# An early-fusion layer on eight cores: the second image's patches get a buffer and a signal of their own, and the start of the program is put in another order

**Profiler page.** One profiled execution on the slowest core, in us unless ns is written; L12 is line 12 of the kernel. 1 busy time (PEld: TensorE's weight loads), 2 busy tenths in 40 slices (PEclk: granted clock), 3 DMA queues, 4 the chain that ended last, 5 costly groups with the idle time before them and its releaser, 6 DMA issues.

```text
span 727.4 us, 13110 instructions; the slowest of 8 cores (721.8 to 727.4 us)
## 1 busy us (share of the span) xinstructions
PE 672.9 (93%) x4736; PEld 616.3 (85%) x4736; DVE 503.3 (69%) x929; ACT 452.1 (62%) x1071; POOL 335.5 (46%) x261
## 2 busy tenths in 40 slices
PE   3688999999999899899999999999999999999980
PEld 2366877887877677799999999999999999999970
DVE  2477476467447636243778898889988899888757
ACT  2363760664287263223687878878788787887562
POOL 0321402121120200202777878778787787878315
PEclk9797999999999889956999999999999999999995
DMA  9900002100200170172847655675557755585103
GB/s 227 263 5 1 0 1 70 67 1 1 101 1 1 40 252 1 55 250 85 303 136 260 218 173 171 222 258 206 176 166 239 245 202 175 171 274 158 48 15 123
DMA packets 25218, 97.54 MB, mean 134 GB/s; under 512 B 3250, under 2 KB 3378, under 8 KB 21826
## 3 DMA queue, kind: packets, MB, share of 16 engines
q1 hardware_dynamic: 25154, 96.71, 40.8%
HBM read 89.98 MB, written 6.72 MB: 133 GB/s over the span
## 4 chain that ended last, share of the span: by engine, by line
PE 54%; DVE 2%; ACT 1%; issue 0%; DVEq 0%
PE ps L1139 25%; PE ps L1152 14%; PE ps L1173 13%; PE ps L1171 1%; DVE out_stats L1485 0%; PE ps L1202 0%; DVE tv_pool L1495 0%; DVE tv L1502 0%; PE ps L1189 0%; ACT sums L1269 0%; DVE products L1509 0%; ACT tv_pool L1257 0%; DVE tv L1509 0%; PE ps L1109 0%; DVE shifts L1480 0%
## 5 line engine op out<-in xcount | busy, mean ns | idle before, releaser
L1354 POOL TENSOR_TENSOR sums<-sums,products 128x512 f32<-128x512 f32 x210 | 273.6, 1330 | 110.3 <-ACT products L1298 97.9
L1139 PE MATMUL ps<-gates,tv 128*128 128x64 f32 x1536 | 192.1, 281 | 0.3 <-DVE ge L1388 0.3
L1139 PEld LDWEIGHTS ps<-gates,tv 128*128 128x128 f32 x1536 | 191.3, 201 | 0.9 <-issue 0.4
L1298 ACT ACTIVATE products<-tv_pool,pool_gates 128x256 f32<-128x256 f32 x420 | 187.7, 506 | 0.3 <-POOL sums L1354 0.3
L1228 ACT CAST w<-ps 128x512 fp32r<-128x512 f32 x98 | 57.5, 587 | 100.2 <-DVE ps L1415 98.0
L1173 PE MATMUL ps<-hid,w 128*128 128x274 f32 x768 | 112.7, 293 | 0.0
L1173 PEld LDWEIGHTS ps<-hid,w 128*128 128x128 f32 x768 | 102.2, 189 | 0.0
L1420 DVE TENSOR_TENSOR w<-ps,w 128x512 fp32r<-128x512 f32 x98 | 67.3, 687 | 24.1 <-ACT w L1228 23.3
L1438 DVE TENSOR_TENSOR acc<-ps,acc 128x546 f32<-128x546 f32 x120 | 83.4, 715 | 0.1
L1415 DVE TENSOR_TENSOR ps<-ps,base 128x512 f32<-128x512 f32 x98 | 67.5, 689 | 17.0 <-PE ps L1139 16.7
L323 POOL TENSOR_TENSOR h<-h,norm_bias 98x512 f32<-98x512 f32 (+1 forms) x12 | 15.0, 1283 | 136.8 <-DVE rows L756 136.8
(11 more groups left out here) (165 smaller groups left out, 925.9 us busy)
## 6 DMA issues: line engine op xcount, KB each, us to landing
tv<-tv_W SPq DMA_DIRECT2D x90, 512.0 KB, 7.4
tv_pool<-tv_W_pool SPq DMA_DIRECT2D x16, 1024.0 KB, 6.7
base<-shared_W SPq DMA_DIRECT2D x16, 512.0 KB, 6.1
raw_patches<-x SPq DMA_DIRECT2D x4, 588.0 KB, 5.3
x_scratch<-xT SPq DMA_DIRECT2D x2, 1096.0 KB, 6.1
x<-x_scratch SPq DMA_DIRECT2D x2, 1096.0 KB, 13.3
v<-w_qkv SPq DMA_DIRECT2D x2, 1024.0 KB, 15.5
tv<-tv_W SPq DMA_DIRECT2D x1, 2048.0 KB, 11.5
```

The lines of the kernel that those rows point to most:

```text
L1139: m = pe.matmul(in_bank(c, k)[:, :, n * STRIPE:(n + 1) * STRIPE], lhs, gates[:], start=True, stop=True)
L1298: nc.scalar.activation(products[:, n // 2 % PRODUCTS, k], tv_pool[tc % 2][:, e], ACT.Copy, scale=pool_gates[:, 2 * pair + k, e:e + 1]).the ...
L1354: nc.gpsimd.tensor_tensor(total, total, products[:, m % PRODUCTS], ALU.add).then_inc(pooled, 1)
```

**Starting point.**

| quantity | value |
|---|---|
| median of three runs | 730.71 us |
| the profiled execution | 729.2 us |
| its span, slowest core (all cores 721.8 to 727.4) | 727.4 us |
| busy PE / DVE / ACT / POOL | 672.9 / 503.3 / 452.1 / 335.5 us |
| granted TensorE clock, mean of the eight cores | 0.943 to 0.947 |
| longest waits of PE before 330 us | 9.7 us for the first weights' high part, 6.3 us for `norm_bias` |

**Reference program.**

```python
h = einsum("bsk,ek->bse", patches, tok_w) + tok_b          # k = 768, e = 512
h = concatenate([h, txt], axis=1)                          # 196 + 77 rows
xn = layernorm(h)
q, v = split(xn @ W_qkv)                                   # 8 heads of 64
a, bmax = norm of q per head, largest norm of a row of xn
attn = softmax(100 * -(|q_t|^2 + |q_s|^2 - 2 q_t.q_s) / (a * bmax + 1e-10))
h = h + (attn @ v) @ W_proj + b_proj
xn = layernorm(h)
g = (relu(xn @ gfc1_w.T + gfc1_b) @ gfc2_w.T + gfc2_b).mean(tokens)
W1m = W1 + einsum("be,efd->bfd", g, tv_W1)                 # b1, W2, b2 likewise
lng = ln_g + 0.03 * (tv_ln_g - ln_g).sum(axis=0)           # lnb likewise
out = relu(xn @ W1m.T + b1m) @ W2m.T + b2m
h = h + layernorm(xn + out) * lng + lnb
```

**Change tried.**

- `raw_second` (in `rows[1]`) receives image 1's patches right after the token weights, under `second_ld`; GpSimd splits them into `second_parts`, which lies in `wg`. Token products of image 1 read from there.
- `rows_ld` now counts four loads. The task vectors' norm rows have `tv_norms_ld` and are issued from ScalarE's queue, the token bias has `tok_bias_ld`. `load_txt(1, 1)` and the load of the gate weights change places.
- The token products of image 0 go by halves of the weights' rows, both tiles for the first half, then both for the second. Seven fp32 products of the identity come ahead of them.
- On TensorE the sums of the norms come after the transposes of image 0; the wait for `norms_dve` stands before the query chunk that writes one of their banks.
- ScalarE: square root of image 0's variance right after the split of the query weights; the split of the projection weights after the high parts of image 0, that of the gate weights after the turned queries. VectorE: statistics of image 0 before the low part of the query weights, the merge of the norms after the low parts of image 0. GpSimd's low part of the value weights waits for image 0's normed rows.

```diff
+        second = wg[:].rearrange("p a b c -> p (a b c)")[:, 0:2 * KC * NPATCH]
+        second_parts = second.rearrange("p (r k n) -> p r k n", r=2, k=KC)
+        raw_second = rows[1][:].rearrange("p a b -> p (a b)")[:, 0:KC * NPATCH].rearrange("p (k n) -> p k n", k=KC)
...
-        ROWS = 16 * 7
+        ROWS = 16 * 4
...
@@ sync
                 load_weights(TOK1)
-                for dst, src in ((tv_gain, tv_ln_g), (tv_bias, tv_ln_b), (gate_bias[:], gfc1_b)):
-                    sp.dma_start(dst, src).then_inc(rows_ld, 16)
+                sp.dma_start(raw_second, x[1]).then_inc(second_ld, 16)
...
                 load_txt(0, 0)
-                sp.dma_start(tok_bias[:], tok_b.partition_broadcast(P)).then_inc(rows_ld, 16)
+                sp.dma_start(tok_bias[:], tok_b.partition_broadcast(P)).then_inc(tok_bias_ld, 16)
                 load_weights(Q)
                 load_weights(V)
-                for dst, src in ((proj_bias, b_proj), (norm_gain, ln_g), (norm_bias, ln_b)):
+                for dst, src in ((norm_gain, ln_g), (norm_bias, ln_b), (proj_bias, b_proj)):
                     sp.dma_start(dst[:], src.partition_broadcast(P)).then_inc(rows_ld, 16)
-                load_patches(1)
+                sp.dma_start(gate_bias[:], gfc1_b).then_inc(rows_ld, 16)
                 load_weights(PROJ)
+                load_txt(1, 1)
                 load_weights(GATE)
-                load_txt(1, 1)
...
@@ gpsimd
+                pool.wait_ge(second_ld, 16)
+                nc.gpsimd.tensor_copy(second_parts[:, 0], raw_second).then_inc(second_high, 1)
+                pool.wait_ge(second_high, 1)
+                nc.gpsimd.tensor_tensor(second_parts[:, 1], raw_second, second_parts[:, 0].bitcast(F32),
+                                        ALU.subtract).then_inc(second_split, 1)
                 pool.wait_ge(v_high, 1)
+                pool.wait_ge(x1_ready[0], NT)
                 nc.gpsimd.tensor_tensor(wv[:, 1], raw_v, wv[:, 0].bitcast(F32), ALU.subtract).then_inc(v_low, 1)
...
@@ tensor
+                def first_tokens():
+                    pe.wait_ge(patch_split, 1)
+                    for half_of in range(2):
+                        for r, (wk, xk) in enumerate(((0, 0), (0, 1), (1, 0))):
+                            pe.wait_ge(w_low if wk else w_high, half_of + 1)
+                            for t, (at, n) in enumerate(TILES[0:2]):
+                                for kc in range(half_of * KH, half_of * KH + KH):
+                                    m = pe.matmul(ps[0:n, tok_banks(0, 0)[t], :], patches[:, xk, kc, at:at + n], tok_wT[:, wk, kc, :],
+                                                  start=(r + kc == 0), stop=(r == 2 and kc == KC - 1))
+                                if half_of == 1 and r == 2:
+                                    m.then_inc(tok_mm[0], 1)
...
                     for k in range(HP2):
+                        if i + p == 0 and QT_BANKS[k] in NORM_BANKS:
+                            pe.wait_ge(norms_dve, 2)
                         columns_out(ps[:, QT_BANKS[k], 0:SE], wq, p, k).then_inc(qT_mm[p], 1)
...
                 pe.wait_ge(id_ready, 3)
-                tokens(0, 0)
-
-                pe.wait_ge(rows_ld, ROWS)
+                for _ in range(EARLY):
+                    pe.matmul(ps[:, WARM_BANK, :], ident[:], ident[:].unsqueeze(1).to_broadcast([P, 4, P]), start=True, stop=True)
+                first_tokens()
+                tokens(0, 1)
+                turn_rows(0, 0, x1_ready, x1T_mm, X1T_BANKS)
+
+                pe.wait_ge(tv_norms_ld, 32)
                 pe.matmul(ps[:, NORM_BANKS[0], :], ones[0:E, :], tv_gain, start=True, stop=True)
                 pe.matmul(ps[:, NORM_BANKS[1], :], ones[0:E, :], tv_bias, start=True, stop=True).then_inc(sums_mm, 1)
-                tokens(0, 1)
-                turn_rows(0, 0, x1_ready, x1T_mm, X1T_BANKS)
-
-                pe.wait_ge(norms_dve, 2)
                 queries(0, 0)
...
@@ scalar
+                act.wait_ge(id_ready, 2)
+                nc.scalar.activation(std[1][:], ones[:, 0:NT], ACT.Sqrt)
+                for dst, src in ((tv_gain, tv_ln_g), (tv_bias, tv_ln_b)):
+                    nc.scalar.dma_start(dst, src).then_inc(tv_norms_ld, 16)
                 act.wait_ge(patch_ld, 16)
                 nc.scalar.copy(patches[:, 0], raw_patches[:]).then_inc(patch_high, 1)
                 for n in (TOK0, TOK1, Q):
                     split_high(n)
+                root_of_variance(0, 0, var1, std1)
                 act.wait_ge(w_ld[V], 16)
                 nc.scalar.copy(wv[:, 0], raw_v).then_inc(v_high, 1)
-                act.wait_ge(patch_ld, 32)
-                for t in range(2):
-                    act.wait_ge(tok_mm[0], t + 1)
-                    at, n = TILES[t]
-                    nc.scalar.copy(patches[:, 0, :, at:at + n], raw_patches[:, :, at:at + n]).then_inc(patch_high, 1)
-                root_of_variance(0, 0, var1, std1)
-                split_high(PROJ)
-                split_high(GATE)
                 act.wait_ge(xT_free[0], 1)
                 high_part(0, 0, x1T_mm, x1T_high, X1T_BANKS)
+                split_high(PROJ)
                 turned_queries(0, 0, range(HP2))
+                act.wait_ge(tok_mm[1], 2)
+                split_high(GATE)
...
@@ vector
-                for n in (TOK0, TOK1, Q):
+                for n in (TOK0, TOK1):
                     split_low(n)
-                for t in range(2):
-                    dve.wait_ge(patch_high, t + 2)
...
-                dve.wait_ge(rows_ld, ROWS)
+                dve.wait_ge(tok_bias_ld, 16)
                 token_statistics(0, 0)
+                split_low(Q)
                 first_norm(0, 0)
-                merge_norms()
                 low_part(0, 0, x1T_high, x1T_low, X1T_BANKS)
+                dve.wait_ge(rows_ld, ROWS)
+                dve.wait_ge(second_split, 1)
+                merge_norms()
                 token_statistics(0, 1)
                 low_queries(0, 0)
```

More of the change, by code:

```diff
@@ L173, in prepare_and_attend @@
         rows_ld, gfc2_ld, id_ready, sums_mm, norms_dve = sem("rows_ld"), sem("gfc2_ld"), sem("id_ready"), sem("sums_mm"), sem("norms_dve")
-        ROWS = 16 * 7
+        tv_norms_ld, tok_bias_ld = sem("tv_norms_ld"), sem("tok_bias_ld")
+        second_ld, second_high, second_split = sem("second_ld"), sem("second_high"), sem("second_split")
+        ROWS = 16 * 4
         patch_ld, patch_high, patch_split = sem("patch_ld"), sem("patch_high"), sem("patch_split")
@@ L205, in gate_banks @@
             return [2, 3, 4, 1] if 2 * i + p + 2 == B else [2, 3, 4, 5]
-        WARM_BANK = 0
+        WARM_BANK, EARLY = 0, 7
         PV_BANKS = [2, 3, 4]
@@ L236, in load_patches @@
                     if n:
-                        sp.wait_ge(patch_split, n + (n > 1))
+                        sp.wait_ge(patch_split, n - 1)
                     sp.dma_start(raw_patches[:], x[n]).then_inc(patch_ld, 16)
@@ L299, in split_patches @@
                 def split_patches(n):
-                    pool.wait_ge(patch_ld, 16 * n + 16)
-                    pool.wait_ge(tok_mm[(n - 1) % 2], 2 * ((n - 1) // 2) + 2)
+                    pool.wait_ge(patch_ld, 16 * n)
+                    pool.wait_ge(tok_mm[0], 2 * (n - 1))
                     nc.gpsimd.tensor_copy(patches[:, 0], raw_patches[:]).then_inc(patch_high, 1)
-                    pool.wait_ge(patch_high, n + 2)
+                    pool.wait_ge(patch_high, n)
                     nc.gpsimd.tensor_tensor(patches[:, 1], raw_patches[:], patches[:, 0].bitcast(F32),
@@ L383, in tokens @@
                                 pe.wait_ge(v_copied[1 - p], NT * before[1] + 1)
-                        pe.wait_ge(patch_split, t + 2 if (i, p) == (0, 1) else 2 * i + p + 1 + (2 * i + p > 0))
+                        if (i, p) == (0, 1):
+                            pe.wait_ge(second_split, 1)
+                        else:
+                            pe.wait_ge(patch_split, max(2 * i + p, 1))
+                        parts = second_parts if (i, p) == (0, 1) else patches[:]
                         at, n = TILES[t]
-                        first = before is None and p == 0 and t == 0
                         for r, (wk, xk) in enumerate(PARTS):
                             for kc in range(KC):
-                                if first and kc % KH == 0 and r < 2:
-                                    pe.wait_ge(w_high if r == 0 else w_low, kc // KH + 1)
-                                m = pe.matmul(ps[0:n, tok_banks(i, p)[t], :], patches[:, xk, kc, at:at + n], tok_wT[:, wk, kc, :],
+                                m = pe.matmul(ps[0:n, tok_banks(i, p)[t], :], parts[:, xk, kc, at:at + n], tok_wT[:, wk, kc, :],
                                               start=(r + kc == 0), stop=(r == 2 and kc == KC - 1))
@@ L862, in _ @@
                 dve.tensor_tensor(patches[:, 1], raw_patches[:], patches[:, 0].bitcast(F32), ALU.subtract).then_inc(patch_split, 1)
-                for n in (TOK0, TOK1, Q):
```

(15 more changed lines are left out.)

**Predicted.** TensorE was taken not to bound the first 45 us but nearly all the rest. Queries gain 12.7 us, about one is given back, leaving 11.5: 730.7 less 11.5 is 719.2 us, range 715.5 to 723.5.

**After the run.** Change in run time: -1.2%.

The changed kernel took 722.74 us (median of four runs, 722.02 to 723.49) against 731.36 us of the kernel before on the same chip. The ratio is 0.9883, 95% interval 0.9862 to 0.9903, which is 8.6 us less.

A forecast was written before the change was run, and what follows sets the result against it.

The forecast's parts named there:

- Queries 12.7 us earlier: Before the first queries: removing TensorE's idle stretch lets queries start at about 33 us instead of 45.7, 12.7 us won.
- The 36 products were put at 10 us: Image 1's token products: they follow image 0's at once, from about 20 us to about 30.
- The early products cost nothing: Start of TensorE: the seven early products run while TensorE would wait anyway; no separate gain or cost in us.
- The give-back of 1.2 us before the values: Queries to values: VectorE's merge delays low queries to about 38.5 and values to about 42.5, leaving 11.5 us.
- the forecast took as overlapping: Before the turned queries: ScalarE's projection split costs about the same time as VectorE's merge and overlaps with it.
- What is won shifts everything behind it, to the end: After the first queries: TensorE is nearly always busy, 126.9 of 130 us, so the remaining 11.5 us reach the end.
- The other side: Long feed-forward stretch: four per cent less granted clock over 330 us costs 13 us, about 732 us; slower has chance 0.03.

**Why the prediction was right, and where it was not.**

**The main cause.** The kernel became 8.6 us faster (722.7 against 731.4) because the stretch between the token products of image 0 and of image 1, in which TensorE mostly stood still, is gone. In the mean of the cores it lasted 6.4 us: 2.7 of waiting for the last of seven row loads (6.3 on the slowest core), 2.6 of norm sums, which now run just ahead of the queries, and 1.1 of waiting for image 1's split patches. Together with image 0's products, which end 3.4 us earlier, this lets image 1's token products start at 19.5 us instead of 29.4. With no stop ahead of them they also take 8.5 us instead of 10.7, and the queries start at 30.8 instead of 42.6. Both waits had to go. With everything changed but the load of these patches put back behind the row loads, the kernel took 735.0 us against 730.0 of the kernel before in the same job (ratio 1.0056); with everything changed but TensorE waiting for the rows again, 731.5 us (ratio 1.0010). Each alone takes the whole gain away.

**Queries 12.7 us earlier: the mechanism right, the size near, in part by luck.** The forecast had them at about 33 us instead of 45.7 on the slowest core. They came at 31.4 (14.3 earlier) there, 11.7 earlier in the mean of eight. Two things moved the size. The 36 products were put at 10 us, from a stretch where TensorE had just stood still and its first products started 0.43 us apart; without a stop they start 0.23 apart and take 8.5 us. And 45.7 was the latest of eight cores, 3.1 us above their mean, since its last row load (28.7 us) and its patches (split at 32.3 us) came latest. The forecast let image 1's products start when the patches are there and split; on that core TensorE came to them from the norm sums without idle, 0.1 us after the split, and it was on five others that it waited for the split. That image 0's products gain by the order by halves of the weights is argued and not shown: no run changed that order alone, and 2.1 of the 3.4 us belong to the early products.

**The early products cost nothing: right, but they also bring something.** They do run while TensorE would wait. Beyond that, they let it reach the upper clock level before the token products begin: with these seven products left out, image 0's products take 9.98 us on core 5 instead of 8.58, and the queries start 2.1 us later in the mean. The forecast had no term for it. The Trainium skill, TensorE: Matmul & The Clock Gate, "What's actually happening", says that the lower clock is the default and activity releases it; the spacing in this trace agrees, 0.85 us between fp32 instructions at first and 0.43 from 6.3 us on.

**The give-back of 1.2 us before the values: right in kind, too small.** From queries to values it takes 10.8 us in the mean instead of 8.3, so 2.6 are given back. The forecast named four operations of VectorE's merge, 0.69 us each and so 2.8 us together, ahead of the low queries, but charged 1.2 for them. They are taken to account for 2.0, of which 1.3 was tested: with two of them moved behind the low queries, the first low query came at best 5.13 us after the queries instead of 6.46. The other 0.6 the forecast took as overlapping: ScalarE splits the projection weights ahead of the turned queries, and on four cores these weights land up to 4.4 us after the queries have begun. With that split moved behind two pairs of turned queries, all cores were alike at 10.26 us. Behind the longer stop the value products are slower too, 10.85 us instead of 10.10 on the slowest cores, and in the mean 0.6 us more of the lead is gone at the first scores.

**What is won shifts everything behind it, to the end: this step failed.** Because TensorE is nearly always busy later, the forecast carried what was left at the values, 11.5 us, to the end. On the slowest cores 11.2 us were there at the first scores, but core 4 of before was there the latest of its eight, by 3.3 us against their mean: in the mean the lead was 8.6. At the second image 8.0 and 6.9 were left. This loss lies in the first unit of attention. There VectorE's subtraction of the attention output's high part, 0.45 us long, met GpSimd's 2.74 us subtraction of image 2's patches and stood still until that ended: it took 1.6 to 2.7 us on six of eight cores. Before, the two were apart on seven cores (on core 0 VectorE's took 0.75 us). GpSimd had gained less than TensorE: its patch copy starts 8.6 us earlier on the slowest cores (74.46 against 83.06), the attention unit 11.3. After the change GpSimd goes from 35.0 us to that copy without waiting for another engine; in the kernel before it still waited 6.1 and 12.2 us for VectorE on that way. With GpSimd made to start after VectorE's subtraction, the unit fell from 67.6 to 65.9 us in the mean, the length of before.

**How the error adds up.** The forecast subtracted 11.5 us; the time fell by 8.6, and the mean end of the eight cores came 7.4 earlier in the profiled executions. In the mean of the cores the queries gained 1.0 less than forecast, 1.4 more was given back before the values, 0.6 behind them, and 1.7 was lost in the first unit of attention, of which 0.5 came back later. The collision is one part among these. Without it the kernel took 720.2 us (730.0 for the kernel before in that job), ratio 0.9844 instead of 0.9883; the intervals of the two ratios overlap. Over four executions of each the mean of the spans was 1.4 us less. Of the 3.5 us between 719.2 and 722.7, another 0.7 is the kernel before itself, 731.4 us beside the changed one and 730.7 in the forecast.

**The other side did not come.** Less granted clock in the feed-forward part was the strongest way to a slower kernel. From 380 us to the end the mean granted clock of a core is 0.973 to 0.975 before and 0.973 to 0.974 after, and the lead stays within 0.6 us from the second image on.

**What to carry to other kernels.**

Where two waits stand one behind the other on the critical engine, ask of each what its removal would be worth with the other still there: here removing one alone brought nothing, twice, and removing both 8.6 us. A lead won at the start is not one number for the whole program; each engine gains its own amount, and where two engines gain differently, operations that passed each other before can meet. Here it was a VectorE subtraction with two inputs in SBUF and a GpSimd subtraction, and the shorter took up to 2.66 us instead of 0.45; look for such pairs in the new order. Read landmarks on all cores and not only on the slowest, which may be slowest just in the stretch that the change repairs.

**What the runs showed of the hardware.**

- A start difference of under 0.1 us decides on 2.2 us: on cores 1 and 3 VectorE's subtraction began 0.09 and 0.03 us ahead of GpSimd's and took 0.45 us; on core 5 it began 0.39 us behind and took 2.65. GpSimd's own operation took 2.96 and 3.02 us on cores 1 and 3 instead of 2.72 to 2.75, so there it is GpSimd's, the later one, that waits.
- One stop begets another: on cores 4, 5 and 7, TensorE's stop of about 2.3 us at 78 to 80 us was followed by the lower clock level (granted 0.50) for 3.4 us, and their unit took 3.3 to 3.7 us more than the 65.4 of core 3, with a blocked time of 2.2. On cores 0, 2 and 6, where the stop was 1.2 to 1.8 us, the granted clock stayed at 1.00.
- The granted clock of the first stretch isn't to be read as the engine's speed. The windows show 1.00 from 0 to 20 us, while without the early products the first eight token products are 0.43 us apart and the later ones 0.23, which is nearly the ratio of the two levels. That trace's first clock record comes only at 13.9 us, where the spacing changes. The spacing of equal products is the surer sign.
- GpSimd's reduction over partitions stands in the profile with 0.38 us, but the next operation on GpSimd starts 6.8 to 7.6 us after its end on the eight cores after the change, with nothing to wait for ("issue"; 7.50 us in the kernel before on core 4), and ahead of its first use after the change 5.92 us pass behind the fill of `v` on core 5, with its input there for over 10 us. So GpSimd's chain has a length of its own and did not follow TensorE all the way.
